# Two-part attention and FFN kernel: third-pass steer woven into the maxima, and batch 0's preparations placed differently

## Chip, core and metric

The kernel runs on one core of one Trainium2 chip. The metric is the time of one execution in microseconds (us). Before the change it is 783.65 us, the median of three runs (783.48 to 786.47). The engines are named as in the profile: PE is TensorE, DVE is VectorE, ACT is ScalarE, POOL is GpSimd, and SP is SyncE, which issues most DMAs. All times below count from the start of the profiled execution's span.

## What is computed

Input x is 8 batches of 256 rows (the "channels") by 1024 columns, and ctx has the same shape. Four layers follow each other, each added to x after a layer normalisation. The change lies in the first of them:

```python
# k = 154 of C = 256; cm = ctx with channels last; x here is layernorm(x)
_, topk_idx = jax.lax.top_k(cm, k)            # per batch and column: the 154 largest channels
crucial_channels = mask of topk_idx;  subcrucial_channels = 1.0 - crucial_channels
crucial_features = crucial_channels * x;      subcrucial_features = subcrucial_channels * x
c_max, c_avg = max and mean over channels of crucial_features (mean scaled by C / k)
s_max, s_avg = the same of subcrucial_features (mean scaled by C / (C - k))
A_S1 = sigmoid(relu(batchnorm(conv1d(concat(c_max, c_avg), conv_w))))   # A_S2 from s_max, s_avg
return crucial_features * A_S1 + subcrucial_features * A_S2
```

The second and the fourth layer are low-rank FFNs with weights A, B and a router Wr each; the third is attention of x against ctx.

## The kernel before

`phase_channels` does the first layer's selection and maps for all batches; `phase_stream` does everything else and starts only when the first has ended. The change touches `phase_channels` alone. Each engine has its own program there, in a written-out order, and engines meet at semaphores. An engine works strictly in the order of its program.

**The search.** For each batch the 154th largest key of each of the 1024 columns is wanted. The keys are ctx transposed (`turn_keys` on PE, four groups, copied to SBUF by `copy_keys` on ACT) and lie as 128 partitions by 8 blocks by 256. A threshold per column is improved in passes. ACT counts the keys above it (`count_pass(b, i)`, eight instructions), and DVE moves the threshold (`steer_by(b, i)`, eight to eleven instructions on 128x8 tiles, with waits on its own results between them by `link`). The first threshold (`first_aim`) comes from the column sums, which PE makes in `sum_keys` (32 matmuls of one column). After passes 0 to 3, `last_pass` on DVE counts exactly and marks the keys above, `put_away` builds `shut` (the keys with those above pushed far below), `nearest` takes the eight largest left per column, `end_key` picks the 154th key, and leaves a proof count. PE adds the proof count over the partitions in `prove`; DVE's `settle` waits for that sum, and writes the mask.

**The x side.** ACT sums and squares the rows of x, and POOL turns that into a scale and a shift (`scale_and_shift`) and normalises x (`normalise`, two instructions that write `xn`). PE transposes `xn` into the PSUM tile `x_ps` (`turn_x`, 16 transposes) and makes its column sums (`sum_x`, 32 matmuls of one column). DVE then forms, per block, the crucial features and their maximum (line 644) and the maximum of the rest (line 652); both are in the generator `features`. POOL folds the crucial features to sums (`gather`, lines 369 to 375, four instructions).

**The order.** DVE works in steps b = 0 to 9 (lines 661 to 697). Step b does for q = b-2 and p = b-1:
nearest(q), end_key(q), steer(b, 0), settle(q), steer(p, 2), eight crucial maxima of q, steer(b, 1), eight other maxima of q, steer(p, 3), last_pass(p), first_aim(b+1), put_away(p).
PE's step b (lines 448 to 465) is: prove(b-2), sum_keys(b+1), turn_keys(b+1) groups 0 and 1, weights in steps 0 and 1, turn_keys(b+1) groups 2 and 3, turn_x(b-1), sum_x(b-1). POOL's loop (line 380) is scale_and_shift(n), normalise(n), gather(n-1). ACT's step b counts (b, 0), (b-1, 2), (b, 1), (b-1, 3), then copies the keys of b+1 between the row sums and squares of x of batch b.
`normalise(b)` waits at line 361 for `crucial_done`, the first crucial maximum of batch b-1, so it begins in the middle of DVE's step b+1.

**The weights.** Six small weight items (A, Wr and B of both FFNs) are loaded, transposed by PE (`turn_weights`, into the halves of `x_ps`) and split into a float16 high part (ACT, `hi_parts`) and low part (DVE, `lo_parts`), one item after each of the first six count passes. Two SBUF slots, halves of the tile `cruc`, hold them, so that a load waits on SP for the transposes two items before (line 211). SP issues every load of `phase_channels` but one, in the order of lines 231 to 246.

Of the kernel before, what the change touches and what calls it, by code (L numbers as in the profile page):

```python
# [13 lines left out]
P = 128  # L14
# [9 lines left out]
H = 8  # L24
# [58 lines left out]
def phase_channels(nc, sb, ps, sem, sems, env):  # L83
# [10 lines left out]
    with scope:  # L94
# [7 lines left out]
        w_in = [cruc[:, 4 * s:4 * s + 4, :].rearrange("p u c -> p (u c)") for s in range(2)]  # L102
# [12 lines left out]
        count = sb("count", [P, DC], F32, scope)  # L115
        level = sb("level", [P, DC], F32, scope)
# [43 lines left out]
        w_loaded, w_turned = sems("w_loaded"), sems("w_turned")  # L160
# [11 lines left out]
        crucial_done, split, folding, folded = (  # L172
            sem(n) for n in ("crucial_done", "split", "folding", "folded"))
        maps_clear, taps_in, last_summed = sem("maps_clear"), sem("taps_in"), sem("last_summed")
# [13 lines left out]
        items = []  # L188
        for i, (a, w, bm) in enumerate(((env["A0"], env["Wr0"], env["B0"]), (env["A1"], env["Wr1"], env["B1"]))):
            items.append((a.rearrange("h r d -> (h r) d"), HR, P, into_down(i, 0, HR), None))  # L190
            items.append((w, H, H, into_down(i, HR, WA), None))
            items.append((bm.rearrange("h (c p) r -> p c h r", p=P), P, P, into_up(i), "up"))
        arrived, per_slot = [], [0, 0]
        for n, item in enumerate(items):
            per_slot[n % 2] += 16 * (DC if item[4] == "up" else 1)
            arrived.append(per_slot[n % 2])
        N_ITEMS = len(items)
        AFTER_PASS = {(0, 0): (0,), (0, 1): (1,), (0, 2): (2,), (0, 3): (3,), (1, 0): (4,), (1, 1): (5,)}
# [7 lines left out]
        def _(sp):  # L206
            def load_weights(n):
                src, rows, _, _, kind = items[n]
                s = n % 2
                if n >= 2:  # L210
                    sp.wait_ge(w_turned[s], n // 2)
                if kind == "up":
                    for c in range(DC):
                        sp.dma_start(w_in[s][:, c * P:(c + 1) * P].rearrange("p (h r) -> p h r", h=H),
                                     src[:, c]).then_inc(w_loaded[s], 16)
                else:
                    sp.dma_start(w_in[s][0:rows, :], src).then_inc(w_loaded[s], 16)
# [23 lines left out]
            for n in range(2, N_ITEMS):  # L241
                load_weights(n)
# [6 lines left out]
        def _(act):  # L249
            act.dma_start(c_in[0][0][:, :], ctx_in[0, 0:P, :]).then_inc(c_loaded[0][0], 16)  # L250

            def hi_parts(n):
                _, _, cols, dest, _ = items[n]
                act.wait_ge(w_turned[n % 2], n // 2 + 1)
                for half in range(2):
                    src = w_ps[n % 2][:, half * HALF:(half + 1) * HALF].rearrange("p (c n) -> p c n", c=4)[:, :, 0:cols]
                    last = act.activation(dest("hi", half), src, ACT.Copy, scale=WS)
                last.then_inc(w_hi, 1)
# [41 lines left out]
            def step(b):  # L300
                passes = ((b, 0), (b - 1, 2), (b, 1), (b - 1, 3))
                for place, (c, i) in enumerate(passes):
# [3 lines left out]
                    for n in AFTER_PASS.get((b, place), ()):  # L306
                        hi_parts(n)
# [9 lines left out]
            copy_keys(0, range(4))  # L317
            for b in range(B + 1):
                step(b)
# [11 lines left out]
        def _(pool):  # L331
# [58 lines left out]
        def _(pe):  # L390
            pe.wait_ge(const_ready, 14)

            def turn_weights(n):
                _, rows, cols, _, _ = items[n]
                s = n % 2
                pe.wait_ge(w_loaded[s], arrived[n])
                if n >= 2:
                    pe.wait_ge(w_split, n - 1)
                for c in range(DC):
                    last = pe.transpose(w_ps[s][:, c * P:c * P + cols], w_in[s][0:rows, c * P:(c + 1) * P],  # L400
                                        ident[0:rows, 0:rows])
                last.then_inc(w_turned[s], 1)
# [45 lines left out]
            def step(b):  # L448
# [5 lines left out]
                if b == 0:  # L454
                    for n in range(0, 4):
                        turn_weights(n)
                if b == 1:
                    for n in range(4, N_ITEMS):
                        turn_weights(n)
                    pe.wait_ge(w_split, N_ITEMS)  # L460
# [8 lines left out]
            sum_keys(0)  # L469
# [7 lines left out]
            pe.wait_ge(chain, 2 * TAPS)  # L477
# [13 lines left out]
        def _(dve):  # L491
# [22 lines left out]
            dve.wait_ge(taps_in, 16)  # L514
            dve.wait_ge(const_ready, 14)
            for ch in range(2):
                for t in range(TAPS):
# [3 lines left out]
                    else:  # L521
                        link(dve.scalar_tensor_tensor(band[ch][:, :], wide[:, t:t + 384], w, band[ch][:, :],
                                                      ALU.mult, ALU.add))
            dve.memset(maps[:, :, :, :, :].rearrange("p a b c d -> p (a b c d)"), 0.0).then_inc(maps_clear, 1)

# [5 lines left out]
            def lo_parts(n):  # L531
                _, _, cols, dest, _ = items[n]
                dve.wait_ge(w_hi, n + 1)
                for half in range(2):
                    src = w_ps[n % 2][:, half * HALF:(half + 1) * HALF].rearrange("p (c n) -> p c n", c=4)[:, :, 0:cols]
# [848 lines left out]
```

## Time and profile before

| | |
|---|---|
| median of 3 runs | 783.65 us |
| the profiled execution: its own time | 784.37 us |
| its span in the profile | 782.6 us |
| mean granted PE clock | 0.80 of full speed |
| PE / DVE / ACT / POOL busy | 78% / 75% / 46% / 23% |
| granted PE clock, 296 to 782.6 us (second part) | 0.95 |
| x_in loads, issue to landing | 4.2 us |
| c_in loads, issue to landing | 6.5 us |

The profile is of one execution; its times are compared with its own 784.37 us. A row of a timeline says when a group of like instructions started, how long it took in all, its engine, the line, the operation, output and input, and the count; in brackets how long the engine had been idle ahead of it and what ended that. The last instruction of `phase_channels` ends at about 296 us of 782.6 us.

### The profile page before, as it was taken

The numbers are of one execution on the slowest core, as the hardware profiler recorded it, in microseconds if no ns is written. First come the engines' busy times: TensorE is split into PE (matmuls) and PEld (weight loads), VectorE is DVE, ScalarE is ACT, GpSimd is POOL, SyncE is SP. The second block draws the span as 40 slices with busy tenths as digits, with TensorE's granted clock in tenths as the row PEclk, the third lists the DMA queues.
The fourth block names the chain that finished last, engine by engine and source line by source line (L and its number), as shares of the span: only waits on it lengthen the run. The fifth ranks groups of instructions, "written<-read, shape, count | busy, mean of one in ns | idle before, by whom it ended". The sixth has DMA issues, their size and how long they took to land.

```text
span 782.6 us, 12343 instructions
## 1 busy us (share of the span) xinstructions
PE 609.3 (78%) x3922; PEld 452.2 (58%) x3922; DVE 584.0 (75%) x1624; ACT 359.5 (46%) x1001; POOL 183.1 (23%) x216
## 2 busy tenths in 40 slices
PE   6543777566725523666599999999999999999997
PEld 5543777565625523554466666666666666666643
DVE  5213898999889974776878888888888878867542
ACT  2558976977974225633423532533335323223100
POOL 1010314303413300031231242142412421424110
PEclk9555555555555555778799999999999999999999
DMA  5380022202100007313002021120220200200001
GB/s 217 57 241 1 28 81 108 85 26 108 54 2 0 1 1 268 108 53 110 0 30 80 28 81 54 54 93 15 81 80 28 79 28 29 82 0 29 28 28 54
DMA packets 30409, 49.49 MB, mean 63 GB/s; under 512 B 18688, under 2 KB 18688, under 8 KB 30352
## 3 DMA queue, kind: packets, MB, share of 16 engines
q1 hardware_dynamic: 30208, 48.32, 18.3%
q10 hardware_dynamic: 144, 0.52, 0.2%
q8 instruction: 22, 0.36, 0.2%
q14 instruction: 35, 0.29, 0.1%
HBM read 40.45 MB, written 8.39 MB: 62 GB/s over the span
## 4 chain that ended last, share of the span: by engine, by line
PE 48%; DVE 8%; issue 3%; ACT 2%; POOL 1%; DVEq 0%; POOLq 0%
PE bank L758 28%; PE q_small L758 5%; PE turned_ps L810 5%; PE f_small L758 2%; PE turned_ps L1016 2%; PE turned_ps L1010 2%; PE l_small L758 2%; DVE resid L1191 1%; DVE nq_st L788 1%; DVE resid L1277 1%; DVE nl_st L788 1%; ACT gate L1120 1%; DVE nq_lo L820 1%; DVE nf_lo L820 1%; ACT base_hi L1127 1%
## 5 line engine op out<-in xcount | busy, mean ns | idle before, releaser
L266 ACT ACTIVATE compared<-keys,lower 128x256 bf16<-128x256 f32 x256 | 126.0, 495 | 40.2 <-DVE lower L542 25.6
L758 PE MATMUL bank<-base_hi,nf_hi 128*128 128x512 f16 x256 | 97.1, 379 | 0.9 <-DVE resid L1191 0.9
L758 PE MATMUL bank<-base_lo,nf_hi 128*128 128x512 f16 x256 | 97.0, 379 | 0.0
L758 PE MATMUL bank<-base_hi,nf_lo 128*128 128x512 f16 x256 | 97.0, 379 | 0.0
L421 PE MATMUL aim_ps<-ones,c_in 128*128 128x1 f32 x256 | 53.0, 341 | 10.9 <-issue 10.3
L421 PEld LDWEIGHTS aim_ps<-ones,c_in 128*128 128x128 f32 x256 | 52.8, 318 | 11.6 <-issue 11.6
L1191 DVE SCALAR_TENSOR_TENSOR resid<-bank,resid 128x512 f32<-128x512 f32 (+1 forms) x64 | 42.4, 688 | 17.5 <-PE bank L758 17.5
L432 PE MATMUL x_ps<-ident,xn 128*128 128x128 f32 x128 | 28.3, 413 | 33.0 <-DVE maps L652 33.0
L1120 ACT ACTIVATE gate<-mask,coef,dcoef 128x128 f32<-128x128 uint8 (+1 forms) x128 | 50.8, 483 | 3.7 <-PE turned_ps L1016 2.9
L411 PE MATMUL c_ps<-ident,c_in 128*128 128x128 f32 x128 | 31.1, 426 | 23.5 <-ACT keys L276 23.5
L266 ACT ACTIVATION_READ_ACCUMULATOR compared<-keys,lower 128x1 f32 x256 | 48.1, 188 | 0.0
L816 ACT ACTIVATE nq_hi<-turned_ps 128x1024 f16<-128x1024 f32 x16 | 16.4, 1023 | 69.1 <-PE turned_ps L810 69.1
L432 PEld LDWEIGHTS x_ps<-ident,xn 128*128 128x128 f32 x128 | 25.8, 223 | 35.0 <-issue 27.3
L796 POOL TENSOR_SCALAR nf_ve<-nf_mv 128x1 f32<-128x1 f32 x16 | 3.5, 219 | 181.1 <-issue 118.1
L758 PE MATMUL bank<-ctx_parts,e_hi 128*128 128x512 f16 x128 | 41.0, 404 | 5.3 <-DVE e_lo L1262 5.3
L364 POOL TENSOR_SCALAR xn<-x_in,rstd_x,shift 128x1024 f32<-128x1024 f32 x16 | 19.0, 1195 | 106.1 <-DVE maps L644 106.0
L758 PE MATMUL q_small<-ctx_parts,nq_hi 128*128 128x256 f16 x256 | 42.8, 273 | 0.0
L758 PEld LDWEIGHTS bank<-base_hi,nf_lo 128*128 128x128 f16 x256 | 25.0, 98 | 30.2
L981 POOL TENSOR_TENSOR resid<-resid,bias_bc 128x1024 f32<-128x1024 f32 (+1 forms) x16 | 37.8, 2359 | 20.2 <-DVE nf_xn L803 20.2
L411 PEld LDWEIGHTS c_ps<-ident,c_in 128*128 128x128 f32 x128 | 26.5, 234 | 26.7 <-ACT keys L276 14.4
L440 PEld LDWEIGHTS sums_ps<-ones,xn 128*128 128x128 f32 x256 | 41.2, 255 | 0.0
L440 PE MATMUL sums_ps<-ones,xn 128*128 128x1 f32 x256 | 40.4, 292 | 0.0
(216 smaller groups left out, 1641.0 us busy)
## 6 DMA issues: line engine op xcount, KB each, us to landing
x_in<-in_x_dram SPq DMA_DIRECT2D x16, 512.0 KB, 4.2
resid<-in_x_dram SPq DMA_DIRECT2D x16, 512.0 KB, 4.1
q_c_in<-in_ctx_dram SPq DMA_DIRECT2D x16, 512.0 KB, 3.3
out_dram<-resid SPq DMA_DIRECT2D x16, 512.0 KB, 2.9
c_in<-in_ctx_dram SPq DMA_DIRECT2D x15, 512.0 KB, 6.5
b_in<-in_L_ffn_W_base_dram SPq DMA_DIRECT2D x8, 512.0 KB, 4.6
c_in<-in_ctx_dram ACTq DMA_DIRECT2D x1, 512.0 KB, 4.8
cruc<-in_L_ffn_A_dram SPq DMA_DIRECT2D x1, 512.0 KB
```

The lines of the kernel that those rows point to most:

```text
L266: last = act.activation(compared[b % 2][:, u, :], keys[b % 3][:, u, :], ACT.Sign, bias=lower[b % 3][:, u:u + 1], accum_out=signs[b % 3][:, ...
L364: pool.tensor_scalar(xn[h][:, :], x_in[b % 2][h][:, :], rstd_x[:, n:n + 1], shift[:, h:h + 1], ALU.mult, ALU.add).then_inc(x_normed, 1)
L411: last = pe.transpose(c_ps[:, at:at + P], c_in[b % 2][h][:, c * P:(c + 1) * P], ident[:, :])
L421: last = pe.matmul(mom_ps[b % 2][:, c:c + 1], c_in[b % 2][h][:, c * P:(c + 1) * P], ones[:, 0:1], start=(h == 0), stop=(h == CH - 1))
L432: last = pe.transpose(x_ps[:, u, h * P:(h + 1) * P], xn[h][:, u * P:(u + 1) * P], ident[:, :])
L440: last = pe.matmul(sum_ps[:, DC * b + c:DC * b + c + 1], xn[h][:, c * P:(c + 1) * P], ones[:, 0:1], start=(h == 0), stop=(h == CH - 1))
L758: last = pe.matmul(acc, w, m, start=(first and n == 0), stop=(final and n == len(pairs) - 1))
L810: last = pe.transpose(self.turned_ps[:, c * P:(c + 1) * P], self.xn[:, c * P:(c + 1) * P], self.ident[:, :])
L816: act.activation(self.hi[s][:, :], self.turned_ps[:, :], ACT.Copy).then_inc(self.hi_ready, 1)
L981: pool.tensor_tensor(r, r, bias_bc[:, :], ALU.add).then_inc(f_biased, 1)
L1120: last = act.activation(gate[:, c, :], mask[:, batch, c, half * P:(half + 1) * P], ACT.Identity, bias=coef[:, 1, bass.ds(n, 1)], scale=dco ...
L1191: dve.scalar_tensor_tensor(r, acc[:, :], scale, r, ALU.mult, ALU.add).then_inc(added, 1)
```

## The change

The third-pass steer of DVE is woven into the maxima: `features(q)` is made before `steer_by(p, 2)`, which runs one maximum after each of its linked instructions, and all that remain of the sixteen run behind it, ahead of `steer_by(b, 1)`. `put_away` now signals a semaphore of its own, `shut_ready`, and `normalise(b)` on POOL waits for it (`b + 1`) where it waited for `crucial_done`. The weight items get a buffer each (halves of `cruc` and `shut`, and the two `xn` tiles), so that the loads of A and Wr wait for nothing; ACT issues the 16 loads of B itself. The order of the items changes (A, Wr, A, Wr, B, B), and DVE makes both the high and the low part of each. The row sums of batch 0's keys are made by DVE from the copied keys in place of `sum_keys(0)` on PE. The two convolution bands, 14 DVE instructions that stood ahead of everything, are made behind the first weights and behind the second steer of step 0.

```diff
-        w_in = [cruc[:, 4 * s:4 * s + 4, :].rearrange("p u c -> p (u c)") for s in range(2)]
+        cruc_half, shut_half = ([t[:, 4 * s:4 * s + 4, :].rearrange("p u c -> p (u c)") for s in range(2)]
+                                for t in (cruc, shut))
+        w_in = [cruc_half[0], xn[0], cruc_half[1], xn[1], shut_half[0], shut_half[1]]
...
-        AFTER_PASS = {(0, 0): (0,), (0, 1): (1,), (0, 2): (2,), (0, 3): (3,), (1, 0): (4,), (1, 1): (5,)}
+            items.append((a.rearrange("h r d -> (h r) d"), HR, P, into_down(i, 0, HR), 16))
+            items.append((w, H, H, into_down(i, HR, WA), 16))
+            ups.append((bm.rearrange("h (c p) r -> p c h r", p=P), P, P, into_up(i), 16 * DC))
+        items += ups
+        SPLIT_IN = {(0, 0): (0,), (0, 1): (1, 2), (1, 0): (3,), (1, 1): (4,), (1, 2): (5,)}
...
             sp.dma_start(c_in[0][1][:, :], ctx_in[0, P:2 * P, :]).then_inc(c_loaded[0][1], 16)
-            load_weights(0)
+            load_keys(1)
             sp.dma_start(taps[:, :], env["conv_w"].rearrange("a c t -> (a c t)").partition_broadcast(P)).then_inc(taps_in, 16)
-            load_weights(1)
-            load_keys(1)
+            for n in range(4):
+                load_weights(n)
             load_x(0)
...
-            for n in range(2, N_ITEMS):
-                load_weights(n)
             load_x(1)
...
+            def load_ups():
+                for n in (4, 5):
+                    src = items[n][0]
+                    for c in range(DC):
+                        act.dma_start(w_in[n][:, c * P:(c + 1) * P].rearrange("p (h r) -> p h r", h=H),
+                                      src[:, c]).then_inc(w_loaded[n], 16)
...
             copy_keys(0, range(4))
+            load_ups()
             for b in range(B + 1):
                 step(b)
...
                 if b >= 1:
                     pool.wait_ge(x_turned, 4 * b)
                     pool.wait_ge(x_summed, b)
-                    pool.wait_ge(crucial_done, DC * (b - 1) + 1)
+                else:
+                    pool.wait_ge(w_turned, 4)
+                pool.wait_ge(shut_ready, b + 1)
...
                 if b == 0:
-                    for n in range(0, 4):
+                    for n in range(0, 3):
                         turn_weights(n)
                 if b == 1:
-                    for n in range(4, N_ITEMS):
+                    for n in range(3, 6):
                         turn_weights(n)
...
-            sum_keys(0)
+            for h in range(CH):
+                pe.wait_ge(c_loaded[0][h], 16)
             turn_keys(0, range(4))
...
+            for n in range(4):
+                dve.wait_ge(keys_copied, n + 1)
+                last = dve.tensor_reduce(row_sum[:, 2 * n:2 * n + 2], keys[0][:, 2 * n:2 * n + 2, :], AX_X, ALU.add)
+            link(last)
...
-            def lo_parts(n):
+            def split_weights(n):
                 _, _, cols, dest, _ = items[n]
-                dve.wait_ge(w_hi, n + 1)
+                dve.wait_ge(w_turned, n + 1)
+                src = [w_ps[n % 2][:, half * HALF:(half + 1) * HALF].rearrange("p (c n) -> p c n", c=4)[:, :, 0:cols]
+                       for half in range(2)]
                 for half in range(2):
-                    src = w_ps[n % 2][:, half * HALF:(half + 1) * HALF].rearrange("p (c n) -> p c n", c=4)[:, :, 0:cols]
-                    last = dve.scalar_tensor_tensor(dest("lo", half), src, WS, dest("hi", half), ALU.mult, ALU.subtract)
+                    last = dve.tensor_scalar(dest("hi", half), src[half], WS, None, ALU.mult)
+                link(last)
+                for half in range(2):
+                    last = dve.scalar_tensor_tensor(dest("lo", half), src[half], WS, dest("hi", half), ALU.mult, ALU.subtract)
                 last.then_inc(w_split, 1)
...
-                link(dve.scalar_tensor_tensor(shut[:, :, :], above[:, :, :], -FAR_BELOW, keys[b % 3][:, :, :], ALU.mult,
-                                              ALU.add))
+                dve.scalar_tensor_tensor(shut[:, :, :], above[:, :, :], -FAR_BELOW, keys[b % 3][:, :, :], ALU.mult,
+                                         ALU.add).then_inc(shut_ready, 1)
+                dve.wait_ge(shut_ready, b + 1)
...
-                for n in AFTER_PASS.get((b, 0), ()):
-                    lo_parts(n)
+                weights(0)
                 if real(q):
                     settle(q)
-                for n in AFTER_PASS.get((b, 1), ()):
-                    lo_parts(n)
-                if real(p):
-                    steer_by(p, 2)
-                work_left = None
+                made_here = None
                 if real(q):
                     if q == 0:
                         dve.wait_ge(maps_clear, 1)
                     else:
                         dve.wait_ge(folding, 3 * q - 2)
-                    work_left = features(q)
-                    for _ in range(8):
-                        next(work_left)
+                    made_here = features(q)
+                if real(p):
+                    steer_by(p, 2, made_here)
+                for _ in made_here or ():
+                    pass
+                weights(1)
+                if b == 0:
+                    make_band(0)
                 if real(b):
                     steer_by(b, 1)
-                for n in AFTER_PASS.get((b, 2), ()) + AFTER_PASS.get((b, 3), ()):
-                    lo_parts(n)
-                for _ in work_left or ():
-                    pass
+                weights(2)
+                if b == 0:
+                    make_band(1)
```

## Rows read from the trace of the kernel before

**Rows 1.** Busy time by stretch: start:end, length, busy us per engine, PEclk, DMA, GB/s.

```profile
166.40:193.50 27.10, 18.66 (x98) 17.80 (x98) 26.05 (x105) 22.36 (x78) 8.22 (x9) 0.56 0.21 79
188.20:191.60 3.40, 3.40 (x30) 3.38 (x29) 3.25 (x17) 0.31 (x1) 0.00 (x0) 0.96 0.00 0
```

**Rows 2.** Timeline of DVE, step 5: start us, us, operation, count.

```profile
166.44 2.71 DVE L594 MAX8 near<-shut 128x8 f32<-128x256 f32 x8
...
171.06 0.14 DVE L609 TENSOR_SCALAR failed<-sums_ps 1x1 int32<-1x1 f32 x1
...
173.43 0.17 DVE L550 TENSOR_SCALAR off<-signs 128x8 f32<-128x8 f32 x1
...
174.94 0.41 DVE L644 CUSTOM_DVE_ANT_0 cruc<-mask,x_ps 128x256 f32<-128x256 uint8 x1
...
177.67 0.29 DVE L550 TENSOR_SCALAR off<-signs 128x8 f32<-128x8 f32 x1
178.00 2.27 DVE L551 TENSOR_TENSOR far<-off 128x8 f32<-128x8 f32 x1
...
183.28 0.42 DVE L652 CUSTOM_DVE_ANT_0 spare<-x_ps,cruc 128x256 bf16<-128x256 f32 x1
...
187.51 0.48 DVE L582 TENSOR_SCALAR_CACHE_REDUCE above<-keys,level 128x256 bf16<-128x256 f32 x1
...
193.48 2.71 DVE L594 MAX8 near<-shut 128x8 f32<-128x256 f32 x8
```

**Rows 3.** Timeline of PE: `turn_x`, `sum_x` (twice) and one `prove`.

```profile
184.20 3.65 PE L432 MATMUL x_ps<-ident,xn 128*128 128x128 f32 x16 [1.60 <-DVE maps L652]
187.64 4.03 PE L440 MATMUL sums_ps<-ones,xn 128*128 128x1 f32 x32
...
241.12 3.65 PE L432 MATMUL x_ps<-ident,xn 128*128 128x128 f32 x16 [15.24 <-DVE maps L652]
244.56 6.83 PE L440 MATMUL sums_ps<-ones,xn 128*128 128x1 f32 x32
253.67 0.59 PE L446 MATMUL sums_ps<-n_good,ones 128*128 128x1 f32 x2 [2.29 <-DVE steps_down L602]
```

**Rows 4.** Timeline of POOL: step 2's `rstd_x`, step 5's normalisation and folds.

```profile
82.37 0.70 POOL L350 TENSOR_TENSOR rstd_x<-ve,minus_half 128x2 f32<-128x2 f32 x1
...
175.56 2.37 POOL L364 TENSOR_SCALAR xn<-x_in,rstd_x,shift 128x1024 f32<-128x1024 f32 x2 [14.36 <-DVE maps L644]
177.90 2.34 POOL L369 TENSOR_TENSOR fold<-cruc 128x1024 f32<-128x1024 f32 x1
...
182.48 0.46 POOL L375 TENSOR_TENSOR part_sums<-fold 128x128 f32<-128x128 f32 x1
```

**Rows 5.** Timeline of DVE: opening of step 8, start of step 9.

```profile
250.27 2.71 DVE L594 MAX8 near<-shut 128x8 f32<-128x256 f32 x8
...
254.37 0.14 DVE L609 TENSOR_SCALAR failed<-sums_ps 1x1 int32<-1x1 f32 x1 [0.38 <-PE sums_ps L446]
...
272.90 2.71 DVE L594 MAX8 near<-shut 128x8 f32<-128x256 f32 x8
```

**Rows 6.** Timeline of all engines, the opening up to step 2.

```profile
9.04 3.89 DVE L522 SCALAR_TENSOR_TENSOR band<-wide,taps,band 128x384 f32<-128x384 f32 x6
...
18.32 0.51 ACT L266 ACTIVATE compared<-keys,lower 128x256 bf16<-128x256 f32 x1
...
26.05 5.32 SPq L214 DMA_DIRECT2D cruc<-in_L_ffn_B_dram  x8
...
36.66 1.29 DVE L536 SCALAR_TENSOR_TENSOR up_lo<-x_ps,up_hi 128x512 f16<-128x512 f32 x2 [3.70 <-ACT up_hi L257]
...
45.63 0.49 ACT L266 ACTIVATE compared<-keys,lower 128x256 bf16<-128x256 f32 x1
...
52.02 6.96 PE L421 MATMUL aim_ps<-ones,c_in 128*128 128x1 f32 x32 [10.30 <-issue]
...
82.27 2.71 DVE L594 MAX8 near<-shut 128x8 f32<-128x256 f32 x8
```

More of the change, by code:

```diff
@@ L115, in phase_channels @@
         count = sb("count", [P, DC], F32, scope)
+        row_sum = sb("row_sum", [P, DC], F32, scope)
         level = sb("level", [P, DC], F32, scope)
@@ L171, in phase_channels @@
         proof, proved, masked, proven = (sem(n) for n in ("proof", "proved", "masked", "proven"))
-        crucial_done, split, folding, folded = (
-            sem(n) for n in ("crucial_done", "split", "folding", "folded"))
-        maps_clear, taps_in, last_summed = sem("maps_clear"), sem("taps_in"), sem("last_summed")
+        shut_ready, crucial_done, split, folding, folded = (
+            sem(n) for n in ("shut_ready", "crucial_done", "split", "folding", "folded"))
+        maps_clear, banded, taps_in, last_summed = (sem(n) for n in ("maps_clear", "banded", "taps_in", "last_summed"))
         tail, maps_scaled, z_done, z_sums, z_var, z_rstd, z_act_in, z_act = (
@@ L207, in load_weights @@
             def load_weights(n):
[L208 to L217, printed above, removed]
+                src, rows, _, _, _ = items[n]
+                sp.dma_start(w_in[n][0:rows, :], src).then_inc(w_loaded[n], 16)
             def load_keys(b):
@@ L301, in step @@
                 passes = ((b, 0), (b - 1, 2), (b, 1), (b - 1, 3))
-                for place, (c, i) in enumerate(passes):
+                for c, i in passes:
                     if real(c):
@@ L305, in step @@
                         count_pass(c, i)
-                    for n in AFTER_PASS.get((b, place), ()):
-                        hi_parts(n)
                 if real(b + 1):
@@ L393, in turn_weights @@
             def turn_weights(n):
-                _, rows, cols, _, _ = items[n]
-                s = n % 2
-                pe.wait_ge(w_loaded[s], arrived[n])
+                _, rows, cols, _, landed = items[n]
+                pe.wait_ge(w_loaded[n], landed)
                 if n >= 2:
@@ L399, in turn_weights @@
                 for c in range(DC):
-                    last = pe.transpose(w_ps[s][:, c * P:c * P + cols], w_in[s][0:rows, c * P:(c + 1) * P],
+                    last = pe.transpose(w_ps[n % 2][:, c * P:c * P + cols], w_in[n][0:rows, c * P:(c + 1) * P],
                                         ident[0:rows, 0:rows])
-                last.then_inc(w_turned[s], 1)
+                last.then_inc(w_turned, 1)
             def turn_keys(b, groups):
@@ L476, in _ @@
             pe.wait_ge(maps_scaled, 2)
-            pe.wait_ge(chain, 2 * TAPS)
+            pe.wait_ge(banded, 2)
             n = 0
@@ L513, in _, with make_band @@
             dve.tensor_scalar(ms[:, :], scale_ps[:, :], KS * KS / P, None, ALU.mult).then_inc(scale_ms, 1)
-            dve.wait_ge(taps_in, 16)
-            dve.wait_ge(const_ready, 14)
-            for ch in range(2):
+            def make_band(ch):
+                dve.wait_ge(taps_in, 16)
+                dve.wait_ge(const_ready, 14)
                 for t in range(TAPS):
@@ L662, in step, with weights @@
                 q, p = b - 2, b - 1
+                def weights(place):
+                    for n in SPLIT_IN.get((b, place), ()):
+                        split_weights(n)
                 if real(q):
```

35 lines of the change are left out of this document (14 added, 21 removed).

## The prediction

> **What bounds the kernel now.** I read the busy table by slices first, then the chain that ended last, then the timeline of each engine up to 296 us, because every edit lies there. The kernel has two parts with a full stop between them (at about 296 us). Nothing of the second part is touched, and it starts when the last small steps on VectorE (DVE) end, so what the change does to the first part reaches the end one to one.
>
> In the first part DVE is the busiest engine: 26.05 of 27.1 us in one batch step [rows 1]. One step of DVE is what I count in, from the start of `nearest` to the next one; it is the time T below. Step 5 reads so [rows 2]: `nearest`, `end_key` and the first steer up to `failed` 4.62 us (171.06 - 166.44); mask 2.37; third-pass steer 1.51; eight first maxima 2.73; second-pass steer 5.61; eight second maxima and fourth-pass steer 4.23 (187.51 - 183.28), of which the maxima 2.73 as above and the steer 1.50; last pass, next aim and `shut` 5.97. Sum 27.04. The second-pass steer has the work of the third-pass one, yet takes 4.1 us more: its small operations stand still beside GpSimd's (POOL's) folds, which run from 177.90 to 182.94 (`far` 2.27 us) [rows 2, 4].
>
> **The wait that is moved.** `normalise(q)` now waits for `shut` of batch q, the last work of DVE's step q+1; before it ran in the middle of that step (175.56, T+9.1) [rows 2, 4]. TensorE (PE) works in program order: `turn_x(q)`, `sum_x(q)`, and only then the next step's `prove(q)`. So these are queued behind the normalisation, and DVE's `settle(q)` waits for `prove(q)`; behind `settle`, in order, stand all features, steers and the last pass. Before, PE was through with `sum_x` long ahead and stood idle for the proof (253.67, idle 2.29 us even in a slow case) [rows 3]. Now, from T: release 0.2 (the xn of 175.56 came 0.2 after the first maximum's end), xn 2.37, release 0.15, `turn_x` to `sum_x` 3.44 (187.64 - 184.20), `sum_x` 6.7 to the next start of 6.83 busy, `prove` to `failed` 0.70 (254.37 - 253.67) [rows 3 to 5]. That is T+13.5 against T+4.62: 8.9 us late. This is the large term.
>
> What it buys: the folds now follow the xn, T+2.5 to T+7.6 (5.04 us from 177.90 to 182.94) [rows 4]. They meet `end_key` and the first steer, whose delay to about T+8 lies under the wait for the proof; if that cover were gone it would cost the same 4.1 us. The second-pass steer is then free of them: -4.1. The steer of the third pass gives its waiting gaps to maxima: eleven small operations at some 0.09 us of their own and sixteen maxima at 0.343 (2.73 / 8) [rows 2] make 6.5 us where 1.51 + 2 x 2.73 = 7.0 stood: -0.5, bounded by 0 and -1.0 (eleven at no cost). ScalarE's fourth-pass count starts once the third aim is out, some 2.6 us into the woven part, and takes 3.9 (8 of 0.49) [rows 6]; woven part and second steer take 8.0, so it is in time while a second steer follows.
>
> The new step: 13.5 + 2.4 + 6.5 + 1.5 + 1.5 + 6.0 = 31.4 against 27.04, +4.3. Steps 2 to 7 are six such: +25.8. Some steps show about 1.4 us more of fetch idle behind `settle` (168.0 us from 82.27 to 250.27 are 28.0 each) [rows 5, 6]; I leave that as it is, and bound what it does by -1.4 and +1.4 a step. Step 8 has no second steer: 13.5 + 2.4 + 6.5 + 0.3 (wait for the fourth pass) + 1.5 + 5.8 = 30.0 against 22.63 (272.90 - 250.27): +7.4 [rows 5]. The last step has only the chain: 13.5 - 4.1 = +9.4, with 4.1 from step 8's opening (254.37 - 250.27) [rows 5]. Together +42.6 if every `sum_x` takes 6.83 us.
>
> **TensorE's clock.** `sum_x` has two prices: 4.03 where the granted clock rose to 2.4 GHz (0.96 of full speed from 188.2 to 191.6, against 0.56 over the step), just behind `turn_x`, and 6.83 at 1.2 GHz [rows 1, 3]. Of the eight before, five read like the fast row, all with PE idle for under 3 us ahead of `turn_x` (1.60 in the row); of the three like the slow row two stood behind a long idle (15.24 in the row) [rows 3]. In the new order PE always stands idle for over 6 us before `turn_x`, so I take six slow and two fast: 2 x 2.8 = 5.6 back, bounds 0 and 22.4.
>
> **The opening (up to step 2, 82.27 us [rows 6]).** `sum_keys(0)` goes from PE (6.96 like 52.02 [rows 6]), so the keys of batch 0 are copied 6.7 us earlier, at 11.6 instead of just before the first count at 18.32. The row sums on DVE run beside the copies (cover: the next term; without it some 0.7, by four maxima of 0.34 over twice the width). But ScalarE now issues the 16 loads of B itself, ahead of that count: 16 x 0.665 (5.32 / 8) = 10.7, so 22.3 [rows 6]. Bounds: nothing, if its issues don't hold it, and 1.0 each.
>
> From 22.3: count 3.9 and steer 1.1, 27.4; split of item 0 on DVE, now both parts, 4 x 0.645 (1.29 / 2), 30.1; PE turns item 2 (8 transposes of 0.23, 1.9), 32.0; its split, 34.7; first band 4.35 (3.89 and the first product 0.46), 39.1; second-pass steer 1.5; second band 4.35; aim, 45.3 [rows 3, 6]. The first count of batch 1 began at 45.63 before [rows 6]: hoisting and moving have cancelled so far. ScalarE is through with its row sums and squares of x by then (38.3 by the same count). The bands, taken from a place where DVE waited for keys, now stand on this path: 8.7 us.
>
> Then comes the gain. PE's `sum_keys(2)` waited for its keys until 52.02, whose load stood on SP behind weight loads that waited for TensorE. Now the A and Wr loads wait for nothing and go out at once, and it starts at 45.3. 52.2; keys turned, 54.1; item 3 turned and split, 56.2; steer 57.7; split 60.4; steer 61.9; split 64.6; steer 66.1; last pass to `shut` 6.0: 72.1 against 82.27, -10.1 [rows 2, 6]. ScalarE's split halves, which stood between its counts, are off it, which is inside this sum. Bounds: if the issues hold nothing, item 0 is not turned before 23.6 (sum_keys(1) 13 to 20, keys, item), which leaves at most 3.8 more, -13.9; with 1.0 per issue 5.4 less, -4.7. Moving x loads, small loads and `turn_weights` between steps: nothing is late next, since these all land in stretches where their users still wait.
>
> **Sum.** +42.6 - 5.6 - 10.1 = +26.9. On the profiled execution's own 784.37 (span 782.6, and 1.8 around it) 811.3; that execution lies 0.7 above the median of 783.65, and on that the forecast is 810.5.
>
> **A rule that bears on this.** The folds' row shows a DVE operation on two SBUF tiles standing still for the length of a POOL operation (`far` 2.27 beside the fold of 2.34) [rows 2, 4]. The Trainium skill, SBUF — State Buffer, section "Who interferes with whom", says that the pair of ports they share is an exclusive lock, taken by DVE operations in a two-port mode, or with two SBUF inputs while GpSimd reads SBUF. The trace agrees for the folds. By the rule the maxima of `nearest`, one input each, leave POOL alone, and the normalisation's new place is free of charge.
>
> **Rivals.**
> 1. *Clock up in every step.* One stretch of PE from xn to the next keys, 19 us without a gap, may hold the clock high: then all eight `sum_x` are fast, 8 x 2.8 = 22.4 back: +32.5 - 22.4 = +10.1, 793.8. For it: five fast ones before. Against: the slow rows came after idle time [rows 3]. The Trainium skill, TensorE: Matmul & The Clock Gate, Part 1, says the default state is throttled and activity releases it, which favours this rival; the stretches of `turn_x` and `sum_x` at 241.12 to 251.4 speak against.
> 2. *The other side: faster.* Place: the chain from xn to `failed`. If PE were at 2.4 GHz from the first transpose, 3.44 and 6.7 would halve, 5.1 less a step, `failed` at T+8.4, just behind the folds: 32.5 - 40.8 = -8.3, 775.4. It decides from 4.1 us a step on. Nothing in the rows has a fast `turn_x` after idle.
> 3. *The lock strikes the other way.* The maxima of `nearest` keep xn out until T+2.7: 8 x 2.6 = 21 more, 831.5. Against: POOL's `rstd_x` beside them took 0.70, though `nearest` had begun at 82.27 [rows 4, 6].
> 4. *The change doesn't do what I read.* If `prove` were not behind `sum_x`, only gains stay: -10.1 - 7 x 0.5 - 6 x 4.1 = -38, 745. For it speaks no row; against it that `prove` stands behind `sum_x` in PE's program, and starts behind it at 253.67 as everywhere [rows 3].
>
> **Chances.** Forecast (some slow, some fast) 0.80; rival 1 0.10; 2 0.03; 3 0.05; 4 0.02. Its own range: five fast and 2 us more from the opening, about 799; all slow and only 5 of the opening, about 821. I give 798 to 821, which leaves the four rivals out. Slower by over 0.5% (4 us, about what can be told from no change) 0.94, within 0.02, faster 0.04.
>
> **What would show it.** Per step: xn starting under `nearest`, `prove` starting right behind `sum_x`, DVE idle for about 5 us before `failed` with PE as releaser, `far` back at 0.17 us in the second steer, steps of 31.4 us (28.5 with a fast `sum_x`). In the opening: first count at 22.3, that of batch 1 at 45.3, step 2 at 72. I am wrong if `failed` stands before T+9 in most steps, or if step 2 starts before 68 or after 77.

## The result, and the profile after

The changed kernel takes 810.93 us (median of 4 runs, 808.34 to 816.73). The kernel before, run beside it, takes 784.32 us. The ratio is 1.0345, interval [1.0282, 1.0408]: slower, by about 27 us. The forecast was 810.5 us. The sum came out almost to the microsecond, yet two of its terms were each about 8 us off, and they cancelled. The wait that costs the time was forecast rightly; that the number is so close is luck.

The profiled execution took 812.49 us. Its page, cut to the head, the busy table and PE's clock by slices:

```profile
span 810.3 us, 12278 instructions
...
PE 604.9 (75%) x3890; PEld 448.6 (55%) x3890; DVE 585.0 (72%) x1640; ACT 356.3 (44%) x989; POOL 183.0 (23%) x216
...
PEclk8555555555555555577879999999999999999999
```

DVE's busy time is that of before (585.0 us; 584.0 before), and the span is 27.7 us longer. No engine got more work. It waits more. The added time lies in the first part: the start of each DVE step, read as in [rows 2], gives this account.

| stretch | before | after | difference | forecast |
|---|---|---|---|---|
| opening, up to step 2 | 82.27 | 80.40 | -1.9 | -10.1 |
| steps 2 to 8 (seven step lengths) | 190.63 | 210.37 | +19.7 | } +37.0 together |
| the last step and its tail | | | +9.3 | } |
| second part | | | +0.5 | 0 |
| span | 782.6 | 810.3 | +27.7 | +26.9 |

Step 5 again, in the timeline of DVE (start us, us, engine, line, operation, count, and in brackets the idle time ahead with its releaser). It answers to [rows 2]:

```profile
171.08 2.71 DVE L601 MAX8 near<-shut 128x8 f32<-128x256 f32 x8
173.83 2.19 DVE L606 TENSOR_TENSOR steps_down<-near 128x56 f32<-128x56 f32 x1
...
176.18 1.19 DVE L609 SCALAR_TENSOR_TENSOR steps_down<-steps_down,pick 128x56 f32<-128x56 f32 x1
...
184.43 0.15 DVE L616 TENSOR_SCALAR failed<-sums_ps 1x1 int32<-1x1 f32 x1 [5.49 <-PE sums_ps L434]
...
186.81 0.17 DVE L556 TENSOR_SCALAR off<-signs 128x8 f32<-128x8 f32 x1
...
193.12 0.17 DVE L556 TENSOR_SCALAR off<-signs 128x8 f32<-128x8 f32 x1
193.33 0.17 DVE L557 TENSOR_TENSOR far<-off 128x8 f32<-128x8 f32 x1
```

DVE stands idle for 5.49 us ahead of `failed`, with the proof on PE as releaser. `failed` comes 13.35 us after the step's start, against 4.62 before. The steer of the third pass with all sixteen maxima takes 6.31 us (193.12 - 186.81), and `far` in the second steer is 0.17 us, where it was 2.27.

POOL and PE in the same step, answering to [rows 3, 4]; the two rows that stand first are PE's in step 3:

```profile
112.90 3.68 PE L420 MATMUL x_ps<-ident,xn 128*128 128x128 f32 x16 [8.86 <-POOL xn L353]
116.36 3.90 PE L428 MATMUL sums_ps<-ones,xn 128*128 128x1 f32 x32
...
171.25 2.37 POOL L353 TENSOR_SCALAR xn<-x_in,rstd_x,shift 128x1024 f32<-128x1024 f32 x2 [22.39 <-DVE shut L595]
173.58 2.36 POOL L358 TENSOR_TENSOR fold<-cruc 128x1024 f32<-128x1024 f32 x1
173.67 3.68 PE L420 MATMUL x_ps<-ident,xn 128*128 128x128 f32 x16 [8.86 <-POOL xn L353]
177.14 6.83 PE L428 MATMUL sums_ps<-ones,xn 128*128 128x1 f32 x32
183.83 0.56 PE L434 MATMUL sums_ps<-n_good,ones 128*128 128x1 f32 x2
```

This is the chain of the forecast, link by link: `shut`, 0.2, xn 2.37, `turn_x`, `sum_x`, proof. On PE steps 3 and 5 differ in one thing, the price of `sum_x`: 3.90 and 6.83 us, after the same 8.86 us of idle time. The granted clock goes with it. Windows over step 3, step 5, and PE's next work in step 5 (start:end, length, busy us of PE, PEld, DVE, ACT and POOL, then PEclk, share of the DMA engines, GB/s):

```profile
110.30:140.00 29.70, 18.35 (x98) 17.49 (x98) 24.89 (x104) 22.80 (x79) 8.25 (x9) 0.56 0.19 72
171.00:202.20 31.20, 21.33 (x98) 20.52 (x98) 24.84 (x105) 22.61 (x78) 8.26 (x9) 0.50 0.19 69
184.40:193.20 8.80, 8.63 (x40) 8.23 (x40) 8.73 (x46) 3.82 (x15) 0.00 (x0) 0.50 0.01 2
```

Over the fast `sum_x` (116.40 to 120.20) it is 0.93 of full speed, over the slow one (177.20 to 183.90) 0.50, which is the 1.2 GHz level.

The opening, all engines, answering to [rows 6]:

```profile
9.04 0.69 DVE L521 TENSOR_REDUCE row_sum<-keys 128x2 f32<-128x512 f32 x1 [1.09 <-ACT keys L264]
...
11.07 14.84 ACTq L245 DMA_DIRECT2D shut<-in_L_ffn_B_dram  x8
...
25.95 5.80 ACTq L245 DMA_DIRECT2D shut<-in_L_ffn_B_stack_dram  x8
31.86 0.51 ACT L254 ACTIVATE compared<-keys,lower 128x256 bf16<-128x256 f32 x1 [20.19 <-issue]
...
44.49 3.89 DVE L511 SCALAR_TENSOR_TENSOR band<-wide,taps,band 128x384 f32<-128x384 f32 x6
...
50.36 3.89 DVE L511 SCALAR_TENSOR_TENSOR band<-wide,taps,band 128x384 f32<-128x384 f32 x6
54.16 0.22 DVE L548 TENSOR_SCALAR lower<-aim_ps,first_low 128x8 f32<-128x8 f32 x1
```

ScalarE is held for 20.6 us by its own 16 issues (14.84 + 5.80), and the first count starts at 31.86, where 22.3 was forecast and 18.32 stood before. Both bands then stand in front of the aim of batch 1. The windows of the two issue stretches show what the first eight were up against: 297 GB/s moved, against 89 beside the second eight. The busy share of the DMA engines is near full in both (1.02 and 0.95).

```profile
11.00:25.90 14.90, 9.41 (x57) 9.15 (x56) 1.66 (x5) 0.60 (x1) 0.00 (x0) 0.73 1.02 297
25.90:31.80 5.90, 0.00 (x0) 0.00 (x0) 0.00 (x0) 0.00 (x0) 0.00 (x0) 0.50 0.95 89
```

### The profile page after: what moved, and what is told of

Read it like the earlier page. It is cut to its first block, busy times and chain, and to the rows that moved or that the text cites. A ratio compares the mean times of both kernels' runs of the same rounds, so it can differ in the third digit from the quotient of the medians.

```text
span 810.3 us, 12278 instructions
## 1 busy us (share of the span) xinstructions
PE 604.9 (75%) x3890; PEld 448.6 (55%) x3890; DVE 585.0 (72%) x1640; ACT 356.3 (44%) x989; POOL 183.0 (23%) x216
## 4 chain that ended last, share of the span: by engine, by line
PE 46%; DVE 8%; issue 3%; ACT 2%; POOL 1%; DVEq 0%; POOLq 0%
PE bank L769 26%; PE q_small L769 5%; PE turned_ps L821 5%; PE f_small L769 2%; PE turned_ps L1027 2%; PE turned_ps L1021 2%; PE l_small L769 2%; DVE resid L1202 2%; DVE nq_st L799 1%; DVE nl_st L799 1%; DVE resid L1288 1%; ACT gate L1131 1%; DVE nq_lo L831 1%; DVE nf_lo L831 1%; ACT base_hi L1138 1%
## 5 line engine op out<-in xcount | busy, mean ns | idle before, releaser
L409 PE MATMUL aim_ps<-ones,c_in 128*128 128x1 f32 x224 | 47.4, 346 | 14.9 <-DVE lower L548 11.0
L409 PEld LDWEIGHTS aim_ps<-ones,c_in 128*128 128x128 f32 x224 | 47.0, 324 | 15.8 <-issue 15.7
L428 PEld LDWEIGHTS sums_ps<-ones,xn 128*128 128x128 f32 x256 | 43.8, 269 | 0.0
L428 PE MATMUL sums_ps<-ones,xn 128*128 128x1 f32 x256 | 42.9, 302 | 0.0
L769 PEld LDWEIGHTS bank<-base_hi,nf_hi 128*128 128x128 f16 x256 | 25.1, 98 | 26.4 <-DVE resid L1202 1.6
```

The source lines that it names most:

```text
L409: last = pe.matmul(mom_ps[b % 2][:, c:c + 1], c_in[b % 2][h][:, c * P:(c + 1) * P], ones[:, 0:1], start=(h == 0), stop=(h == CH - 1))
L428: last = pe.matmul(sum_ps[:, DC * b + c:DC * b + c + 1], xn[h][:, c * P:(c + 1) * P], ones[:, 0:1], start=(h == 0), stop=(h == CH - 1))
L769: last = pe.matmul(acc, w, m, start=(first and n == 0), stop=(final and n == len(pairs) - 1))
```

## Experiments

Every ratio is to the kernel before, run beside the experiment on the same chip. In the diffs `-` is the changed kernel (or, where said, the kernel before) and `+` the experiment.

### Normalisation back in its old place (early_xn)

```diff
+                    pool.wait_ge(crucial_done, DC * (b - 1) + 1)
                 else:
                     pool.wait_ge(w_turned, 4)
-                pool.wait_ge(shut_ready, b + 1)
```

> The changed kernel with one wait put back: the normalisation of batch b waits for the first crucial maximum of batch b-1 again, not for shut. Theory A (the late normalisation puts turn_x and sum_x in front of the proof on PE, and DVE's settle waits for it): failed is back at T+4.6 after the start of nearest in every step, steps 2 to 7 shrink from 30.6 us on average to about 24 (4.6 + 2.4 + 6.5 + about 2.5 for a second steer that meets the last folds + 1.5 + 6.0 = 23.5, and ScalarE's own work of about 23), step 8 by 7, the last by 9: some 55 less than the changed kernel, 755 to 760, below the kernel before as well. Rival (the order of steers and maxima on DVE, not the wait, makes the steps longer): the steps stay near 30 and the time near 811.

Measured: 776.61 us, 0.9897 [0.9858, 0.9936]. So undoing this one wait takes the ratio from 1.0345 to 0.9897, 35 us. `failed` is back at T+4.62, and the steps take 25.7 us (27.2 to 27.5 where a step carries fetch idle). The direction and the place are shown. The size I had expected (755 to 760) was too good, and the timelines of DVE and POOL say why:

```profile
144.43 1.00 DVE L565 SCALAR_TENSOR_TENSOR go<-far,off 128x8 f32<-128x8 f32 x1
...
145.76 0.84 DVE L570 TENSOR_TENSOR go<-go,gain 128x8 f32<-128x8 f32 x1
...
151.36 1.14 DVE L556 TENSOR_SCALAR off<-signs 128x8 f32<-128x8 f32 x1
```

```profile
144.22 2.38 POOL L353 TENSOR_SCALAR xn<-x_in,rstd_x,shift 128x1024 f32<-128x1024 f32 x2 [10.60 <-DVE maps L651]
148.76 2.36 POOL L358 TENSOR_TENSOR fold<-cruc 128x1024 f32<-128x1024 f32 x1 [2.17 <-DVE maps L651]
151.20 1.27 POOL L360 TENSOR_TENSOR fold<-fold 128x512 f32<-128x512 f32 x1
```

Operations of 0.17 us take 0.84 to 1.14 while POOL normalises (from 144.22) or folds (from 148.76). Weaving has only changed which of them meet POOL. With all maxima ahead of the second steer the folds still run into it.

### The proof ahead of the column sums (prove_first)

```diff
+                if real(b - 2):
+                    sum_x(b - 2)
                 if real(b - 1):
                     turn_x(b - 1)
-                    sum_x(b - 1)
```

(the new place is behind `turn_keys` of the step, and `sum_x` waits there for its own batch's proof)

> The changed kernel, its late normalisation kept, but sum_x of batch q stands on PE behind the next step's key transposes, so that only turn_x is ahead of the proof. Theory A by parts: of the 8.9 us (slow clock) or 5.7 (fast) that the proof is late, sum_x is 6.7 or 3.8 and xn with turn_x the rest. failed then stands at T+7 to T+8 whatever the clock (behind the folds that end at T+7.6), the steps are about 26 to 27 us, the end about 6 earlier: about 781. Rival (turn_x or the port alone holds the proof): failed stays at T+10 to T+13 and the time near 811.

Measured: 782.38 us (10 runs, 777.15 to 787.6), 0.9961 [0.9931, 0.999]. `failed` stands 6.5 to 9.95 us into the step, and steps 2 to 8 take 188.8 us against 210.4. The normalisation is at least as late as in the changed kernel, and only the 32 column sums no longer stand ahead of the proof: that alone gives 30 us back of 35. In steps 5 to 7 it is even later, 3.05, 2.59 and 0.98 us into the step instead of 0.16, because it now waits for the `sum_x` of the batch before. There `failed` comes at T+8.6 to T+9.95, where T+8 was expected at the latest. PE's timeline in step 5 shows the new order:

```profile
168.72 3.28 PE L420 MATMUL x_ps<-ident,xn 128*128 128x128 f32 x16 [2.72 <-POOL xn L353]
171.83 0.28 PE L433 MATMUL sums_ps<-n_good,ones 128*128 128x1 f32 x2
```

### Only the late normalisation, in the kernel before (before_late)

```diff
-                    pool.wait_ge(crucial_done, DC * (b - 1) + 1)
+                pool.wait_ge(shut_ready, b + 1)
```

(and `put_away` signals `shut_ready` as in the change)

> The kernel before with one edit alone: the normalisation of batch b waits for shut of batch b. Theory A: the whole loss lies in this wait. failed at T+10.3 (fast sum_x) or T+13.4 (slow), the second steer free of the folds (1.5 us instead of 5.6), steps of 28.6 or 31.7 us plus the fetch idle, step 8 near 28 and the last step some 8 longer; the opening unchanged (step 2 at 82.3). About 815. Rival (in the old order of steers and maxima the wait is hidden by the folds' stall that it removes): within 3 us of the kernel before.

Measured: 816.62 us, 1.042 [1.0378, 1.0461], as expected. Step 2 starts at 82.52, as before the change, and `failed` comes at T+10.2 to T+13.35. This one line costs as much as the whole change.

### Only the weave, in the kernel before (before_weave)

```diff
-                if real(p):
-                    steer_by(p, 2)
...
                     work_left = features(q)
-                    for _ in range(8):
-                        next(work_left)
+                if real(p):
+                    steer_by(p, 2, work_left)
+                for _ in work_left or ():
+                    pass
...
-                for _ in work_left or ():
-                    pass
```

> The kernel before with the other edit of DVE's order alone: the third-pass steer woven into the maxima, all sixteen ahead of the second steer, normalisation where it was. By the run with the early normalisation (steps of 25.7 without fetch idle, where the xn of POOL now meets the woven steer and the folds part of the second steer) the steps are 1.3 us shorter than before, about 9 to 10 in all: 776. Rival (that run's gain came from the opening and the weights): no change, 785.

Measured: 777.13 us, 0.9908 [0.9872, 0.9943], as expected. The weave alone makes the kernel faster by some 7 us, under 1%, with an interval wholly below 1. Its undisturbed steps take 25.7 us where 27.0 stood, and `far`, which took 2.27 us, is 0.17. What is left of the folds' harm lies in two neighbours of 1.13 and 0.70 us.

### The B loads issued by SP (ups_on_sp)

```diff
             copy_keys(0, range(4))
-            load_ups()
```

(SP issues the same 16 loads behind `load_keys(2)`)

> The changed kernel, but SyncE issues the 16 loads of B behind the loads of the keys of batch 2, instead of ScalarE ahead of its first count. Theory B (ScalarE's issues, which took 20.6 us of its queue, hold the first count from 12.9 to 31.9, and the whole opening with it): the first count starts at 13, item 0 is split from 22.0, the aim of batch 1 comes near 39.5 instead of 54.2, step 2 begins near 66 instead of 80.4: about 14.5 less, 796. Rival (the opening is bound by the chain of weight turns and splits between PE and DVE, the count only waits beside it): step 2 within 3 us of 80.4 and the time within 3 of 811.

Measured: 794.82 us, 1.0108 [1.0045, 1.0172], as expected. In the opening's timeline:

```profile
11.64 14.15 SPq L239 DMA_DIRECT2D shut<-in_L_ffn_B_dram  x8
12.73 0.51 ACT L260 ACTIVATE compared<-keys,lower 128x256 bf16<-128x256 f32 x1 [1.34 <-DVE lower L549]
...
25.83 6.10 SPq L239 DMA_DIRECT2D shut<-in_L_ffn_B_stack_dram  x8
...
40.54 0.51 ACT L260 ACTIVATE compared<-keys,lower 128x256 bf16<-128x256 f32 x1 [8.16 <-DVE lower L553]
```

The issues are as dear on SP (14.15 + 6.10), but nobody waits behind them there. The first count starts 19.1 us earlier, that of batch 1 at 40.54 instead of 54.47, and step 2 at 66.47 instead of 80.40.

### The bands in the gaps of the first counts (bands_early)

```diff
+                if b == 0:
+                    make_band(0)
+                    make_band(1)
                 if real(b):
                     steer_by(b, 0)
```

(and not behind the weights and the second steer)

> The changed kernel with its two bands made right behind the first aim, where DVE waits 23 us for the first count, instead of behind the weights and the second steer of step 0. Theory D (the two bands, 4.35 us each, stand on the opening's path in the changed kernel): the aim of batch 1 comes 8.7 earlier (45.5 instead of 54.2), step 2 at 71.7 instead of 80.4, about 802. Rival (ScalarE's row work and key copies, which end near 47.5, or PE bound that stretch): the aim is not earlier than 47, step 2 near 74, 805; or no change, 811.

Measured: 801.21 us, 1.0234 [1.019, 1.0278], as expected. The aim of batch 1 comes at 44.95 against 54.16, step 2 at 71.19 against 80.40, both 9.2 us earlier. Of these the two bands are 8.5 (in the changed kernel each holds DVE for 4.25: from 44.04 to 48.29 and from 49.91 to 54.16). The other 0.7 is the first count, which ended that much earlier here (the steer behind it starts at 35.20 against 35.93). The bands now lie under ScalarE's issues.

### Is the idle time of PE what sets its clock? (keep_warm, keep_warm2)

```diff
             def turn_x(b):
+                if b >= 1:
+                    pe.wait_ge(split, 4 * b)
+                for k in range(32):
+                    pe.transpose(x_ps[:, k % 8, 0:P], ident[:, :], ident[:, :])
                 pe.wait_ge(x_normed
```

> The changed kernel with 32 extra transposes of the identity on PE ahead of each turn_x, in the 8.9 us in which it stands idle; they add work and change no result. Theory C (the clock rises by activity, so the idle time ahead of turn_x makes sum_x slow in some steps): turn_x and sum_x are both fast in every step (near 1.9 and 3.3 us), failed stands near T+8.4, steps of about 27 to 28 us, 25 to 35 less in all: about 780. Rival 1 (transposes of this kind do not raise the clock, or it falls again at once): sum_x stays at 6.8 in some steps, the time near 811, or above it by up to 1 us a step where the extra work runs past the arrival of xn.

Measured: 805.62 us, 1.0247 [1.0198, 1.0296]; 780 was expected, a miss. PE's timeline shows two steps of it:

```profile
83.29 1.97 PE L424 MATMUL x_ps<-ident,xn 128*128 128x128 f32 x16 [2.91 <-POOL xn L353]
...
111.34 3.68 PE L424 MATMUL x_ps<-ident,xn 128*128 128x128 f32 x16 [5.41 <-POOL xn L353]
```

`turn_x` took 1.97 us where PE had been idle for 2.91 and 3.31 us, and 2.83 to 3.68 in the six others, where it had been idle for 3.40 to 5.51. That looked like a rule of the gap's length. The next kernel tests it with 16 more transposes, released by the next batch's first aim, so that the gap is short in every step.

> The changed kernel with 32 extra transposes on PE ahead of turn_x as before, and 16 more released by the next batch's first aim, 2.4 us before the start of nearest. In the run with 32 alone turn_x kept the high clock in the two steps where PE had then idled 2.9 and 3.3 us, and had lost it where the idle was 3.9 us and more. Theory C2 (the length of the idle ahead of turn_x decides): with the idle cut to about 3 us turn_x is fast (near 1.9 us) in most of the eight steps and failed stands at T+8.5 there; about 790. Rival (the clock's moment is not set by this gap): a mixture of T+8.5, 10.3 and 13.4 as before, and 805.

Measured: 795.42 us, 1.0122 [1.0083, 1.016]. The gaps are 1.9 to 3.1 us in every step, and yet:

```profile
112.28 1.96 PE L428 MATMUL x_ps<-ident,xn 128*128 128x128 f32 x16 [2.89 <-POOL xn L353]
...
140.56 3.12 PE L428 MATMUL x_ps<-ident,xn 128*128 128x128 f32 x16 [3.12 <-POOL xn L353]
```

Only two of eight `turn_x` took 1.96, the others 2.69 to 3.63, and three `sum_x` were slow. The theory that the length of the idle gap decides has fallen. What these runs do show is that a `turn_x` at twice the speed exists: two of eight in each of them, none of eight in the changed kernel. That the activity ahead of it brings this is argued from these counts, of one execution each. What sets the moment of the rise stays open.

### POOL kept out of the small steps (two_gaps, two_gaps_bands)

If the port is the trouble and not the order, POOL should run beside DVE operations that it does not stop. Those are, by the rows so far, the maxima that read PSUM, the last pass and `nearest`. The kernel is the changed one with SP's B loads and:

```diff
-                pool.wait_ge(shut_ready, b + 1)
+                    pool.wait_ge(crucial_done, DC * b)        # all crucial maxima of batch b - 1
...
             def gather(b):
                 pool.wait_ge(crucial_done, DC * b + DC)
+                pool.wait_ge(last_begun, b + 2)               # first instruction of last_pass(b + 1)
...
+                pool.wait_ge(shut_ready, b + 2)               # ahead of folds 2 to 4
```

> A version meant to beat both: the changed kernel with SyncE issuing the loads of B behind the keys of batch 2, the normalisation released by the eighth crucial maximum (so that it runs beside the second eight, which read PSUM), the first fold released by the first instruction of the last pass, and the other three folds by shut, beside nearest. Theory: none of DVE's small operations then meets a POOL operation. Step 2 at 66.5, failed at T+4.6, steps of 23.5 to 24.5 us (22.5 on DVE, about 23 on ScalarE), about 745. Rival: ScalarE or the clock bounds the step at 26 or more, 760; or last pass and nearest do stand still beside the folds (2.4 and 2.6 us a step), 775.

Measured: 739.56 us, 0.9415 [0.9386, 0.9443]. The step lengths up to step 7 fell by 4.2 to 4.7 us from those before the change, step 8 by 2.2; undisturbed ones take 22.4 against the 27.04 of [rows 2]. Step 2 starts at 68.47, 2 us later than expected. POOL and DVE in one step of 22.4:

```profile
127.41 0.42 DVE L669 CUSTOM_DVE_ANT_0 spare<-x_ps,cruc 128x256 bf16<-128x256 f32 x1
...
130.37 0.17 DVE L565 TENSOR_TENSOR far<-off 128x8 f32<-128x8 f32 x1
...
139.23 2.71 DVE L611 MAX8 near<-shut 128x8 f32<-128x256 f32 x8
```

```profile
127.70 2.38 POOL L359 TENSOR_SCALAR xn<-x_in,rstd_x,shift 128x1024 f32<-128x1024 f32 x2 [6.80 <-DVE maps L661]
133.90 2.37 POOL L365 TENSOR_TENSOR fold<-cruc 128x1024 f32<-128x1024 f32 x1 [3.83 <-DVE above L596]
139.34 1.27 POOL L368 TENSOR_TENSOR fold<-fold 128x512 f32<-128x512 f32 x1 [3.07 <-DVE shut L605]
```

The normalisation lies under the second eight maxima, the first fold under the last pass, and the rest under `nearest` of the next step. `nearest` is 2.71 us as ever, the maxima are 0.42, and no small operation is stalled.

The last kernel adds the bands of batch 0 on either side of the first steer:

```diff
+                if b == 0:
+                    make_band(0)
                 if real(b):
                     steer_by(b, 0)
+                if b == 0:
+                    make_band(1)
```

> The version with B's loads on SyncE and POOL's work in the gaps, with the first band made behind the first aim and the second behind the first steer, both while DVE waits (4.2 and 5.5 us). Theory D: ScalarE's wait of 8.5 us for the aim of batch 1 (at 40.96) goes, step 2 at 60 instead of 68.5, about 731. Rival (the row work of ScalarE or the weight turns take over): step 2 between 62 and 68, 733 to 739.

Measured: **730.19 us** (5 runs, 729.76 to 732.61), 0.932 [0.9294, 0.9347]. Step 2 starts at 59.54. This version beats both kernels, the one before by 54 us. It keeps the weave, the row sums on DVE and the buffers per weight item of the change; of these only the weave was tried by itself. The place of the normalisation and that of the loads of B hid their worth.

## Why the prediction was right or wrong

**The wait that moved: right, and shown.** Releases, durations and order came as written. `failed` came at T+13.35 to 13.42 (forecast 13.5) with a slow `sum_x`, and T+10.24 to 10.36 (10.6) with a fast one. Slow steps took 31.1 us (31.4), and 32.39 the one with fetch idle. Fast steps took 29.55 to 29.90 (28.5), which includes the 1.4 us of fetch idle that I had left out and bounded. Three runs tie it down: alone it costs as much as the whole change (1.042), without it the change is a gain (0.9897), and with the proof ahead of `sum_x` most of it is gone (0.9961).

**The folds and the weave: right.** They now meet `end_key` (2.19 and 1.19 us) under the wait for the proof, and the woven part took 6.31 against 6.5. The rule that I drew from the Trainium skill (SBUF — State Buffer, "Who interferes with whom") held: `nearest` took 2.71 us with the xn beside it, so rival 3 fell.

**TensorE's clock: the two prices right, the selector wrong and so the count.** I took two fast `sum_x` of eight, since PE now stands idle for over 6 us ahead of each `turn_x`. Four were fast (86.35, 116.36, 208.26, 270.19). The step that failed is the selector: I read idle time ahead of `turn_x` as what decides, and steps 3 and 5 stand on either side of the price after the same 8.86 us. The trace before already held a row against it, the third slow `sum_x` of my count, which came after a short idle:

```profile
101.44 3.65 PE L432 MATMUL x_ps<-ident,xn 128*128 128x128 f32 x16 [1.86 <-DVE maps L652]
104.89 6.83 PE L440 MATMUL sums_ps<-ones,xn 128*128 128x1 f32 x32
```

What does decide stays open. The two further fast ones gave back 5.6 us more than forecast. The other 2.4 us are the steps being some 0.3 us shorter than I had summed (31.1 for 31.4; step 8 26.64 for 27.2). So the late steps cost 29.0 and not 37.0.

**The opening: wrong by 8.2 us.** The term that failed is ScalarE's 16 issues at 0.665 us. I took that price from a stretch at 26.05 in which no load of x or keys was under way. Here the eight of the first item went out behind loads of x and keys, at 297 GB/s, and took 1.86 each (14.84 / 8); the second eight took 0.73 (5.80 / 8). 20.6 us instead of 10.7 is beyond my upper bound of 1.0 each too. The delay of 9.6 us at the first count runs through to the aim of batch 1 (54.16 against 45.3) and to step 2 (80.40 against 72.1), which is outside the 68 to 77 that I had named as the sign of being wrong. ups_on_sp shows it from the other side: with the issues out of ScalarE's way step 2 comes 13.9 us earlier. The bands were priced right: 8.7 forecast, 8.5 measured.

**The sum.** +8.2 from the opening, -8.0 from the steps, +0.5 from the second part, and rounding: 27.7 against 26.9. The time was hit by luck: two errors of one size had different signs. The range carried the first only as far as -4.7 for the opening, and it was -1.9.

**The rivals.** Rival 1 (all `sum_x` fast) and rival 2 (a fast `turn_x`) did not happen: the `turn_x` of all eight chains took 3.50 to 3.68 us. keep_warm shows that a fast one exists. For rival 1 I had counted on a long stretch of work to hold the clock high; in step 5 PE had worked without a pause since 173.67, and its clock from 184.40 to 193.20 was still 0.50. Rival 4 (the proof not behind `sum_x`) fell with PE's order. That two_gaps came to 739.56, near its price of 745, does not speak for it: there POOL's work and the loads of B are placed otherwise.

## What to carry to other kernels

Before a producer is moved later, list what is queued behind its consumer on an in-order engine: here 48 matmuls of no urgency stood ahead of a two-matmul proof that everything waited for, and either moving the producer back or letting the proof go first was worth 30 us. Place a GpSimd operation by what VectorE runs beside it, not by where its data are ready: here maxima that read PSUM and an accumulating pass bore it, and short dependent operations on SBUF stood still for up to its whole length. Take the price of a DMA issue from a stretch with like loads in flight, and don't give an engine that must count next the job of issuing.

## What the hardware showed that I had not expected

- **Issuing a DMA can hold the issuing engine for far longer than its own price.** The same eight loads took 14.84 us to issue behind loads of x and keys on ScalarE, 14.15 on SP, and 5.32 us on SP before the change [rows 6], with none of those in flight. The long stretch is the one in which 297 GB/s were moved; there were 73 beside the issues at 26.05 before the change, and 89 beside the second eight on ScalarE (0.73 each). A full DMA share alone does not do it, as it was 0.95 beside those second eight. That the large loads in flight are the cause is argued from these rows; it was not tried by itself.
- **The price of `sum_x` isn't set by PE's idle time ahead of `turn_x`.** 3.90 and 6.83 us followed the same 8.86 us. Where `turn_x` comes late, the time of a kernel also scatters more from run to run: 8.4 us over four runs of the changed kernel, 9.3 in ups_on_sp and 9.7 in bands_early, against 2.4 in early_xn, 2.1 in before_weave and 5.2 over 13 runs of the kernel before. In prove_first, where `xn` waits for a `sum_x` in some steps, it is 10.4 over ten runs. That would fit fast and slow `sum_x` falling differently in each execution, but only one execution of each was looked into.
- **POOL beside the right work cost nothing here.** In two_gaps xn, `fold` and the smaller folds run beside maxima with an input in PSUM (0.42 us each), the accumulating last pass (0.48) and `nearest` (2.71), all unchanged. Beside operations on SBUF tiles of 128x8 or 128x56, `fold` turned 0.2 us into up to 2.27. The Trainium skill, SBUF — State Buffer, section "Who interferes with whom", says that an instruction of at most one SBUF input outside the two-port modes leaves GpSimd alone, and one with two such inputs does not. The trace agrees for `nearest` (one input, 2.71 us with and without POOL) and for `far` and the 128x56 operations (two inputs). `off`, with one SBUF input, took 1.14 us beside a fold in early_xn; that fits the rule only if it ran in a two-port mode, which no row shows.
